# Attention of a four-layer block: norms by two scalars, routing from PSUM, three head-sum matmuls fewer, weighing on GpSimd, one clip for four units

**Profile.** One profiled execution on the slowest core, in us unless ns is written; L12 is line 12 of the kernel. 1 busy time (PEld: TensorE's weight loads), 2 busy tenths in 40 slices (PEclk: granted clock), 3 DMA queues, 4 the chain that ended last, 5 costly groups with the idle time before them and its releaser, 6 DMA issues. The chain is left out here.

```text
span 3543.4 us, 53044 instructions
## 1 busy us (share of the span) xinstructions
PE 2925.1 (83%) x19328; PEld 2113.7 (60%) x19328; DVE 1843.6 (52%) x3708; ACT 1338.6 (38%) x2331; POOL 1436.3 (41%) x1718
## 2 busy tenths in 40 slices
PE   2899999999999986799992119989898969499998
PEld 1455555555555554678872117868686859488876
DVE  1266667767776665123334858393939345223332
ACT  1566655656666642122220105242524224122221
POOL 2755666666656641234432422010101115424333
PEclk9999999999999997899996559999999989699999
DMA  8400010111001010443332343231414079433342
GB/s 283 138 25 31 31 31 31 31 32 60 31 31 31 25 35 32 137 146 129 131 130 76 132 138 90 73 115 60 128 51 136 2 227 301 149 123 127 132 140 82
DMA packets 225223, 339.84 MB, mean 96 GB/s; under 512 B 37367, under 2 KB 133753, under 8 KB 223472
## 3 DMA queue, kind: packets, MB, share of 16 engines
q1 hardware_dynamic: 187856, 248.75, 22.2%
q10 hardware_dynamic: 20768, 42.21, 3.6%
q0 software_dynamic: 16384, 45.99, 3.5%
HBM read 206.70 MB, written 134.82 MB: 96 GB/s over the span
## 5 line engine op out<-in xcount | busy, mean ns | idle before, releaser
L382 POOL TENSOR_SCALAR a_e<-a_e 128x512 f32<-128x512 f32 x640 | 411.2, 643 | 114.2 <-ACT a_e L690 64.1
L1073 PE MATMUL e_ps<-e_w,e_hT 128*128 128x256 f32 x2048 | 447.7, 379 | 1.6 <-ACT e_hT L1091 1.6
L908 DVE TENSOR_TENSOR a_weight<-a_ps,keep 128x512 int32<-128x512 int32 x640 | 396.6, 682 | 88.3 <-PE a_ps L505 88.3
L690 ACT ACTIVATE a_e<-a_ps 128x512 f32<-128x512 f32 x640 | 330.2, 603 | 258.1 <-PE a_ps L480 257.8
L1073 PEld LDWEIGHTS e_ps<-e_w,e_hT 128*128 128x128 f32 x2048 | 386.6, 190 | 54.1 <-ACT e_hT L1091 2.4
L1091 ACT ACTIVATE e_hT<-e_ps,e_b 128x512 f32<-128x512 f32 x256 | 176.5, 690 | 591.0 <-PE e_ps L1061 591.0
L1061 PE MATMUL e_ps<-e_rowsT,e_w_halves 128*128 128x512 f32 x1536 | 365.9, 398 | 10.0 <-POOL e_w_halves L1007 10.0
L684 ACT ACTIVATE a_weight<-a_weight 128x2048 f32<-128x2048 f32 x160 | 305.4, 1909 | 105.2 <-DVE a_weight L908 105.2
L1061 PEld LDWEIGHTS e_ps<-e_rowsT,e_w_halves 128*128 128x128 f32 x1536 | 292.3, 190 | 72.4 <-issue 10.8
L1103 DVE TENSOR_TENSOR e_rowsT<-e_ps,e_rowsT 128x512 fp32r<-128x512 f32 x64 | 41.2, 686 | 468.0 <-ACT e_rowsT L1084 468.0
L1406 POOL TENSOR_TENSOR s_tbd<-s_qv,head_of 128x2048 f32<-128x2048 f32 x8 | 30.8, 3873 | 549.9 <-ACT s_qv L1634 549.9
(11 more groups left out here) (231 smaller groups left out, 5435.8 us busy)
## 6 DMA issues: line engine op xcount, KB each, us to landing
e_w<-in_w SPq DMA_DIRECT2D x64, 1024.0 KB, 9.1
rows<-a_blank ACTq DMA_DIRECT2D x2, 16512.0 KB, 86.7
e_rows<-rows SPq DMA_DIRECT2D x32, 1032.0 KB, 5.3
s_hb<-hT SPq DMA_DIRECT2D x64, 512.0 KB, 4.0
yT<-s_yts SPq DMA_DIRECT2D x64, 256.0 KB, 2.1
o_yT<-yT SPq DMA_DIRECT2D x16, 1024.0 KB, 7.4
a_x<-in_x SPq DMA_DIRECT2D x16, 512.0 KB, 4.6
a_xres<-in_x SPq DMA_DIRECT2D x16, 512.0 KB, 4.3
```

The lines of the kernel that those rows point to most:

```text
L382: pool.tensor_scalar(unit, unit, HIGH, LOW, ALU.min, ALU.max).then_inc(clip_step, 1)
L690: act.activation(e_ring[:, G % E_RING, r, :], ps[:, unit_no["E", n, g, r] % BANKS, :], ACT.Exp, scale=0.25).then_inc(exp_done, 1)
L908: dve.tensor_tensor(w_ring[:, G % W_RING, r, :].bitcast(I32), ps[:, unit_no["W", n, g, r] % BANKS, :].bitcast(I32), keep[:, KEEP[g % 5], : ...
L1073: last = pe.matmul(ps[:, 6 + t % 2, 0:D], hT[:, u, j, t * P:(t + 1) * P], w2_sb[:, u, j, :], start=(j == 0), stop=(j == HC - 1))
```

**Starting point.**

| | us |
|---|---|
| time, median of 3 runs (3549.9 to 3552.11) | 3550.78 |
| the profiled execution's own time | 3545.13 |
| its span | 3543.4 |
| TensorE busy | 2925.1 (83%) |
| VectorE busy | 1843.6 (52%) |
| GpSimd busy | 1436.3 (41%) |
| ScalarE busy | 1338.6 (38%) |

**Computes.**

```python
def _layernorm(x, axis=-1, eps=1e-05):
    m = jnp.mean(x, axis=axis, keepdims=True)
    v = jnp.var(x, axis=axis, keepdims=True)
    return (x - m) / jnp.sqrt(v + eps)
...
def _eml(x, agg, eps=EPS):
    return jnp.log(jnp.abs(x) + eps) - jnp.log(agg + eps)
...
L = jnp.einsum('bhqd,bhkd->bhqk', q, k) * scale
mask = jnp.tril(jnp.ones((t, t), dtype=L.dtype))[None, None]
k_y = _split_heads(x @ w_ky.T)
L_y = jnp.einsum('bhqd,bhkd->bhqk', q, k_y) * scale
agg = jnp.sum(jnp.exp(jnp.clip(L_y, -15.0, 15.0)) * mask, axis=-1, keepdims=True) + EPS
r = _eml(L, agg)
w = jax.nn.softplus(r) * mask
A = w / (jnp.sum(w, axis=-1, keepdims=True) + EPS)
out = jnp.einsum('bhqk,bhkd->bhqd', A, v)
return out @ w_proj.T
...
# expert layer: routing
score = jax.nn.softmax(xf @ Wg + bg, axis=-1)
gate = jnp.max(score, axis=-1)
idx = jnp.argmax(score, axis=-1)
onehot = jax.nn.one_hot(idx, n_exp, dtype=jnp.int32)
pos = jnp.sum((jnp.cumsum(onehot, axis=0) - 1) * onehot, axis=-1)
keep = pos < cap
...
x = x + attention(_layernorm(x))
x = x + experts(_layernorm(x))
x = x + state_space(_layernorm(x))
x = x + experts(_layernorm(x))
```

**Modification.**

- The layer norms take mean and inverse deviation as two scalars of one `tensor_scalar`, where the deviation was a broadcast tensor of a `scalar_tensor_tensor`. GpSimd adds the epsilon that VectorE added.
- ScalarE evicts q twice, each time scaled by a column of `parity`; GpSimd made these products from a raw copy.
- The sums of v over earlier tiles are added on GpSimd (`v_sum`), so that each of the head sums of tiles 1 to 3 needs two matmuls; they needed one for each tile up to their own.
- VectorE adds the values turned back straight from PSUM to the head sums; before, it copied them and GpSimd added them. The weighing goes from VectorE to GpSimd, at step 50 in place of 46.
- The clip of four units is one GpSimd instruction after all four exponentials.
- The choice of expert works in the PSUM bank, and the comparison and product of the tie-break become one instruction a tile.
- The second epsilon is added with the first, from PSUM. `oT` has a tile of its own.
- The head sums move from steps 25, 26, 27 to 24, 26, 28; the transposes of the heads from 48 to 53, with the output projection; the token statistics from 61 to 60; the token transposes, logits and places from 64, 65, 68 to 65, 66, 69.

```diff
@@ -156,11 +156,11 @@
             -3: (("ky", 1, "ACT"),), -2: (("q", 1, "ACT"),), 0: (("k", 0, "DVE"), ("v", 0, "DVE")),
             2: (("v", 1, "DVE"),), 3: (("k", 1, "DVE"),), 13: (("aggT", 0, "DVE"),),
             20: (("rT", 0, "DVE"),), 22: (("rT", 1, "DVE"),),
-            25: (("cum", 0, "DVE"),), 26: (("cum", 1, "DVE"),), 27: (("cum", 2, "DVE"),), 31: (("cum", 3, "DVE"),),
+            24: (("cum", 0, "DVE"),), 26: (("cum", 1, "DVE"),), 28: (("cum", 2, "DVE"),), 31: (("cum", 3, "DVE"),),
             34: (("av", 0, "ACT"),), 36: (("av", 1, "ACT"), ("back", 0, "DVE")), 38: (("back", 1, "DVE"),),
             39: (("av", 2, "ACT"),), 41: (("av", 3, "DVE"), ("back", 2, "DVE")), 43: (("back", 3, "DVE"),),
-            48: (("oT", 0, "DVE"), ("oT", 1, "DVE")), 49: (("proj", 0, "DVE"),), 50: (("proj", 1, "DVE"),),
-            64: (("zT", 0, "DVE"), ("zT", 1, "DVE")), 65: (("logits", 0, "DVE"),), 68: (("place", 0, "DVE"),)}
+            53: (("oT", 0, "DVE"), ("oT", 1, "DVE")), 54: (("proj", 0, "DVE"),), 55: (("proj", 1, "DVE"),),
+            65: (("zT", 0, "DVE"), ("zT", 1, "DVE")), 66: (("logits", 0, "DVE"),), 69: (("place", 0, "DVE"),)}
     FIRST, LAST = -16, WIN * (BATCH - 1) + 72
 
 
...
-        oT = xnT
+        oT = sb("a_oT", [P, DC, SEQ])
...
+                pool.wait_ge(exp_done, START + ROWG * (G + 1))
+                e = e_ring[:, G % E_RING, :, :]
+                flat = e.rearrange("p r n -> p (r n)")
+                pool.tensor_scalar(flat, flat, HIGH, LOW, ALU.min, ALU.max).then_inc(clip_step, 1)
+                pool.wait_ge(clip_step, START + G + 1)
 
                 form = FORMS[g % 5]
-                for r in range(ROWG):
-                    pool.wait_ge(exp_done, START + ROWG * G + r + 1)
-                    unit = e_ring[:, G % E_RING, r, :]
-                    pool.tensor_scalar(unit, unit, HIGH, LOW, ALU.min, ALU.max).then_inc(clip_step, 1)
-                pool.wait_ge(clip_step, START + ROWG * (G + 1))
                 last = None
                 for _, _, at in form:
-                    d = e_ring[:, G % E_RING, :, at:at + P]
+                    d = e[:, :, at:at + P]
                     last = pool.affine_select(out=d, in_=d, compare_op=ALU.is_ge, fill=0.0, base=0,
                                               pattern=[[0, ROWG], [1, P]], channel_multiplier=-1)
                 last.then_inc(e_ready, 1)
+
+            def weigh(n):
+                pool.wait_ge(rden_ready, START + n + 1)
+                was_read(pool, "back", n, 3)
+                if n + 1 < BATCH:
+                    filled(pool, "rT", n + 1, 1)
+                pool.tensor_tensor(o[:, :, :].rearrange("p t (h d) -> p (t h) d", d=HD),
+                                   t1[:, n % 2, :, :, 0:HD].rearrange("p t h d -> p (t h) d"),
+                                   rden[:, :, :].rearrange("p t h -> p (t h)").unsqueeze(2)
+                                   .broadcast_to([P, TILES * HEADS, HD]), ALU.mult).then_inc(o_ready, 1)
...
                 for n in range(BATCH):
                     at = s - WIN * n
                     if at == -15:
-                        pool.wait_ge(veps_ready, START + n + 1)
+                        pool.wait_ge(mv_ready, START + n + 1)
+                        if n:
+                            pool.wait_ge(xn_ready, START + n)
+                        pool.tensor_scalar(veps[:, :], mv[:, :, 1], LN_EPS, None, ALU.add).then_inc(rstd_step, 1)
+                        pool.wait_ge(rstd_step, START + n + 1)
                         pool.tensor_tensor(rstd[:, :], veps[:, :], c["power"][:, :], ALU.pow).then_inc(rstd_ready, 1)
-                    if at in (-4, -1):
-                        k = 0 if at == -4 else 1
-                        was_read(pool, "q", n, k)
-                        if n >= 2:
-                            pool.wait_ge(w_full, START + ROWG * (GROUPS * (n - 2) + 5 * (k + 1)))
-                        for e in range(2):
-                            last = pool.tensor_tensor(q[:, n % 2, k, e, :], qraw[:, k, :],
-                                                      parity[:, e:e + 1].broadcast_to([P, SEQ]), ALU.mult)
-                        last.then_inc(q_ready, 1)
                     if at == 15:
                         pool.wait_ge(inv_ready, START + n + 1)
                         filled(pool, "rT", n - 1, 1)
@@ -431,16 +433,25 @@
                         pool.tensor_copy(rx[:, :, :, :].rearrange("p t h d -> p (t h) d"),
                                          inv2[:, :, :].rearrange("p t h -> p (t h)").unsqueeze(2)
                                          .broadcast_to([P, TILES * HEADS, HD])).then_inc(rx_ready, 1)
-                    if at == 44:
-                        was_read(pool, "cum", n, 3)
-                        was_read(pool, "back", n, 3)
-                        a = t1[:, n % 2, :, :, :].rearrange("p t h d -> p (t h d)")
-                        pool.tensor_tensor(a, a, av[:, :, :, :].rearrange("p t h d -> p (t h d)"), ALU.add)\
-                            .then_inc(t2_ready, 1)
-                    if at == 62:
-                        pool.wait_ge(zveps_ready, START + n + 1)
+                    if at == 12:
+
+                        was_read(pool, "v", n, 1)
+                        filled(pool, "cum", n - 1, 3)
+                        part = [v[:, n % 2, t, :, 0:HD + 1] for t in range(TILES)]
+                        pool.tensor_tensor(v_sum[:, 0, :, :], part[0], part[1], ALU.add).then_inc(v_sum_step, 1)
+                        pool.wait_ge(v_sum_step, START + 2 * n + 1)
+                        pool.tensor_tensor(v_sum[:, 1, :, :], v_sum[:, 0, :, :], part[2], ALU.add)\
+                            .then_inc(v_sum_step, 1)
+                    if at == 50:
+                        weigh(n)
+                    if at == 61:
+                        pool.wait_ge(zmv_ready, START + n + 1)
+                        if n:
+                            pool.wait_ge(z_ready, START + n)
+                        pool.tensor_scalar(zveps[:, :], zmv[:, :, 1], LN_EPS, None, ALU.add).then_inc(zrstd_step, 1)
+                        pool.wait_ge(zrstd_step, START + n + 1)
                         pool.tensor_tensor(zrstd[:, :], zveps[:, :], c["power"][:, :], ALU.pow).then_inc(zrstd_ready, 1)
-                    if at == 66:
+                    if at == 67:
                         count_earlier(n)
                     if at == 70:
                         scatter(n)
...
             def e_scores(n, g):
                 k = g // 5
                 if g % 5 == 0:
-                    pe.wait_ge(q_ready, START + 2 * n + k + 1)
+                    was_read(pe, "q", n, k)
                     was_read(pe, "ky", n, k)
                 for r in range(ROWG):
                     out, strip = unit_free("E", n, g, r), rows_of(r)
...
                 last.then_inc(misc_full, 1)
 
             def cumulative(n, t):
-                out = free("cum", n, t)
-                for s in range(t + 1):
-                    last = pe.matmul(out[:, 0:HEADS * (HD + 1)], upper if s == t else ones,
-                                     v[:, n % 2, s, :, 0:HD + 1], start=(s == 0), stop=(s == t))
+                if t == 0:
+                    pe.wait_ge(v_sum_step, START + 2 * n + 2)
+                out = free("cum", n, t)[:, 0:HEADS * (HD + 1)]
+                last = pe.matmul(out, upper, v[:, n % 2, t, :, 0:HD + 1], start=True, stop=(t == 0))
+                if t:
+                    front = v[:, n % 2, 0, :, 0:HD + 1] if t == 1 else v_sum[:, t - 2, :, :]
+                    last = pe.matmul(out, ones, front, start=False, stop=True)
                 last.then_inc(misc_full, 1)
 
             def heads_turned(n, k):
...
             def read(kind, n, i):
                 if kind == "xT":
                     filled(act, "v", n - 1, 1)
-                    filled(act, "proj", n - 3, 1)
                     dst = xnT[:, i, :]
                 elif kind == "ky":
                     if n:
                         act.wait_ge(e_full, START + ROWG * (GROUPS * (n - 1) + 5 * (i + 1)))
                     dst = kyT[:, i, :]
                 elif kind == "q":
-                    after(act, q_ready, 2 * (n - 1) + i + 1)
-                    dst = qraw[:, i, :]
+
+                    if n >= 2:
+                        act.wait_ge(w_full, START + ROWG * (GROUPS * (n - 2) + 5 * (i + 1)))
+                    filled(act, kind, n, i)
+                    act.activation(q[:, n % 2, i, 0, :], ps[:, bank_of(kind, n, i), :], ACT.Copy, scale=parity[:, 0:1])
+                    dst = q[:, n % 2, i, 1, :]
                 else:
                     heads_free(act, n, i)
                     dst = headT[:, i % 2, :]
                 filled(act, kind, n, i)
-                act.activation(dst, ps[:, bank_of(kind, n, i), :], ACT.Copy).then_inc(act_read, 1)
+                act.activation(dst, ps[:, bank_of(kind, n, i), :], ACT.Copy,
```

(144 more changed lines are left out.)

**After the run.** Change in run time: +1.6%.

The changed kernel takes 3608.59 us (3599.98 to 3619.3), the kernel before 3551.45 us in the same comparison: ratio 1.0162, interval 1.0134 to 1.019. It is slower by about 57 us; 41 us faster was forecast.

A forecast was written before the change was run, and what follows sets the result against it. TensorE was taken to set attention's pace, busy 382 of 400 us. Head sums -27 us and the token-row wait -14 us gave -41 us: 3510 us predicted, range 3488 to 3536, faster 0.87.

The forecast's parts named there:

- Three head-sum matmuls fewer: Attention on TensorE: head sums go from 10 to 7 matmuls a sequence, saving 1.7 us each, 27 us in all.
- a shorter wait for the token rows: TensorE's 1.9 us wait a sequence before the token transposes closes; half counted, 0.95 us times 15, 14 us.
- everything else is off the path: Clip, parity products, 1088-column addition and weighing on GpSimd, second q eviction on ScalarE: no gain counted; drain a few us either way.
- 77 us a sequence: Time of one sequence in attention's steady stretch, from 20 head-sum matmul passes each, 208 in 800 us.
- The rival of the prediction: Late q eviction on ScalarE delays exponentials; TensorE waits 3 us more a sequence, replacing old waits: 3572 us; slower 0.06.

**Why the prediction was wrong.**

**What the prediction said.** Three head-sum matmuls fewer give 27 us, a shorter wait for the token rows 14 us, everything else is off the path: 41 us faster. Measured was 57 us slower.

**The main cause is the new place of the head transposes, the output projection and the weighing in the step table.** With these three alone put back to the old steps the kernel took 3532.98 us, 76 us less than the changed kernel's 3608.59 and 16 us less than the kernel before. With the whole step table put back and all changed instructions kept, it took 3551.69 us, the time of before. (A step is one twentieth of a sequence's turn in the pipeline, some 4 us; steps are counted from the sequence's first exponential scores, and the older sequences do their later work in the same twenty.)

**The step that failed: it treated moved work as costing nothing.** The prediction listed the moves only where they helped one wait. The two transposes and the projection had stood in steps 8 to 10 of each sequence, where TensorE has little else and VectorE is behind. They were put into steps 13 to 15, where TensorE was full. Steps 13 to 15 grew from 10.1 to 17.0 us, and steps 8 to 10 lost 3.5. Against the kernel that differs in this placement alone, steps 8 to 10 gave up 5.1 us, the length of the moved matmuls, and steps 11 to 15 took 9.2 us. The matmuls are the same; what differs is what TensorE waits for:

- At step 11 the scores took 3.02 us in place of 1.17, as their banks were not free. VectorE was still at the place arithmetic, which works out where each token's row is scattered to and which the change had moved one step nearer. With the projection in its old place that arithmetic took as long, but TensorE had 1.95 us of projection to do ahead of the first weight scores and 1.99 us behind them, and the scores took 1.17 us.
- At step 13 it waited about 1 us in most sequences for the weighing, which GpSimd reached only after the four scatters of an older sequence (5.0 us), and 1.1 to 2.3 us for the bank of the turned heads, which VectorE read after four weight evictions.
- In the drain it waited 9.14 us for the last weighing, again behind scatters, which themselves had to wait for VectorE's targets. From the last weight score to the end of attention it took 59 us, with the three at their old steps 41 us.

The waits and the stretched scores come to 3.5 us a sequence of the 4.0 us between the two periods (82.7 and 78.7 us): waits 52.0 us against 37.9 in 800 us, or 5.4 against 3.7 us a sequence, and 1.85 us for the scores of step 11.

**The 27 us for the three matmuls were about right.** With ten head-sum matmuls again in the kernel with the three at their old steps, 29.6 us came on top (3562.55 us, spread over 23 us), so the term was real in that setting. The prediction's 77 us a sequence was a little short: sequences began 78.5 us apart, which changes this term by less than 1 us.

**The wait for the token rows, counted at 14 us, gave almost nothing.** This is the second step that failed. The wait fell from 1.9 to 1.2 us a sequence, and one of 0.5 us for the same sequence's turned tokens came behind it; 0.2 us a sequence is left, some 3 us in all, where 0.95 was counted. The reason is an operation that was taken for cheaper: the row normalisation was 0.73 us an instruction as `scalar_tensor_tensor` and is 1.40 us as `tensor_scalar`. In the changed kernel four of them took 5.36 us from 625.00 on, the first and the third 1.97 and 2.06 us long, each ending 0.15 us after a clip of GpSimd, the second and the fourth 0.79 us long, each ending 0.14 to 0.15 us after a mask:

```profile
625.00 5.36 DVE L756 TENSOR_SCALAR a_row<-a_row,a_zmv,a_zrstd 128x256 f32<-128x256 f32 x4
```

```profile
624.92 1.90 POOL L377 TENSOR_SCALAR a_e<-a_e 128x2048 f32<-128x2048 f32 x1
...
627.61 1.89 POOL L377 TENSOR_SCALAR a_e<-a_e 128x2048 f32<-128x2048 f32 x1
```

With the clip in four instructions of 0.61 us they took 0.56 us each, and TensorE's wait for them was gone. So these instructions wait out the GpSimd instruction that runs, and a longer one holds them longer. The Trainium skill, SBUF — State Buffer, under "SBUF: two separate sides", says that a VectorE instruction in a two-port mode, or one with two SBUF inputs against a GpSimd instruction that reads SBUF, shares a port pair with GpSimd, and that the one that starts first has it for its whole instruction. The pairs of start and end above agree.

The same hold eats the gain where the step table is the old one. There the token rows themselves took 1.99 us, but the four `tensor_scalar` that normalise the input rows of the next sequence took 4.57 us, against 2.73 us for the `scalar_tensor_tensor` of before; the place arithmetic behind them came late, and TensorE waited 2.1 us a sequence for it at the head transposes, where it had waited 0.3 us. So without the moves, too, the 41 us were not there: the time was that of before.

**What the prediction held off the path was not so.** It counted the clip and GpSimd's work as slack. With the clip in four instructions the changed kernel took 3679.13 us, 71 us more: TensorE then waited 36.8 us for the weighing and 36.8 us for the masked exponentials within 800 us. GpSimd's busy share of 49% hid that its order, clips, scatters, weighing, ends on TensorE's path. This holds for the changed step table; under the old one the clip was not tried.

**The rival of the prediction was a small part.** It was that ScalarE evicts q only after the weight scores of two sequences earlier, so that exponentials queue behind it, priced at 3 us a sequence. ScalarE does stand idle 2.2 us a sequence before it evicts q, until those weight scores (L516) are there:

```profile
L683 ACT ACTIVATE a_q<-a_ps,parity 128x512 f32<-128x512 f32 x20 | 13.7, 687 | 45.0 <-PE a_ps L532 22.9 <-PE a_ps L516 22.1
```

The first exponential of a sequence starts 4.57 us after its first scores, where it was 3.94 us, the scores of step 1 stretch from 1.56 to 2.11 us, and in every kernel with this eviction steps 0 and 1 take 0.7 us more than before (5.26 and 5.86 us against 5.10 and 5.31). No run took it out alone, so its share is argued from the trace. The kernel with the three at their old steps has it and is faster than before.

**What stays open.** With head transposes, projection and weighing at their old steps the steady period is 78.7 us, no shorter than the 78.5 us before; the gain of 16 us lies in the drain (the last sequence takes 170.2 us from its first exponential scores to the end of attention, before 189.6), and which change shortened the drain was not tried. Steps 4 to 7 and 11 are 2.6 us shorter there than before; steps 0 to 3 are 1.3 us longer, of which 0.7 go with ScalarE's eviction and 0.6 with the new steps of the routing, and step 8 is 1.4 us longer, of which 1.1 us is a head sum that moved there. That the row normalisation would be cheaper in its old form beside the long clip was not tried. How the 76 us divide among transposes, projection and weighing was not separated; moving the weighing alone by one step, ahead of the scatters, made the changed kernel 49 us slower for another reason: a cast of four elements waited out the weighing, 1.87 us in place of 0.17, and the weight evictions came late.

**What to carry to other kernels.**

In a pipeline on a fixed step table, a moved operation is a change of its own: take the length of each step before, ask which engine is behind in the step that loses the work and which is full in the step that gets it, and price both. Look also at what stands ahead of the moved work in the queue of its new engine; here four scatters did. A `tensor_scalar` of VectorE was cheap here only while GpSimd ran nothing long.

**What the runs showed of the hardware.**

- Some VectorE instructions from SBUF to SBUF end with the GpSimd instruction that runs beside them, whatever their size: a cast of four elements 1.87 us in place of 0.17, a compare of 64 elements 1.49 us in place of 0.22, a normalisation of 256 columns 2.06 us where the shortest took 0.40. Not all do: beside a clip, reductions of 64 elements kept their 0.21 to 0.22 us, and beside a mask a reciprocal of four its 0.18 us. The weight evictions, which read PSUM, kept their 0.68 us throughout.
- One clip of 128x2048 on GpSimd takes 1.89 us, four of 128x512 take 2.6 us: 0.7 us less with three instructions fewer.
- The weighing, 128x1024, takes 1.95 us on GpSimd and 1.28 us on VectorE.
- A stall has a second price. After 4 us with 0.09 us of matmuls, over which the granted clock averaged 0.86, it was 0.50 for the next 4 us, the 1.2 GHz level, and the eight passes of the head transposes took 1.97 us in place of 1.09.
